# Every third batch of source rows selected by TensorE instead of gathered, in the second edge stage of a graph network

**Profiler page.** How to read it: one execution, slowest core, us unless ns; L and a number is a source line. 1 busy time by engine, 2 the same in 40 slices (tenths; PEclk the granted TensorE clock), 3 DMA queues, 4 the chain that set the end, 5 groups by cost and what they waited for, 6 DMA issues and landing times. The chain is left out here.

```text
span 6680.8 us, 97436 instructions
## 1 busy us (share of the span) xinstructions
PE 5060.9 (76%) x27199; PEld 3662.1 (55%) x27328; DVE 3969.6 (59%) x6382; ACT 1469.0 (22%) x7578; POOL 4199.4 (63%) x3386
## 2 busy tenths in 40 slices
PE   3988888888577777755777777857787877609998
PEld 2444444444455555545666666744454554409997
DVE  4877878786222222244455554556566666598997
ACT  1211211111000000001333333410000000007775
POOL 4888888884566666633666666636565655416775
PEclk7999999998556665555677777778898998859999
DMA  3333333331111111111111111123333333401111
GB/s 80 72 73 67 74 67 73 66 73 31 34 34 33 33 33 33 34 14 23 30 32 31 31 31 30 32 53 99 94 105 98 104 105 96 95 15 49 49 49 34
DMA packets 482312, 369.12 MB, mean 55 GB/s; under 512 B 354913, under 2 KB 377890, under 8 KB 482266
## 3 DMA queue, kind: packets, MB, share of 16 engines
q1 hardware_dynamic: 371363, 269.23, 14.5%
q0 software_dynamic: 104448, 94.21, 9.1%
q10 hardware_dynamic: 6454, 5.13, 0.2%
HBM read 332.64 MB, written 35.55 MB: 55 GB/s over the span
## 5 line engine op out<-in xcount | busy, mean ns | idle before, releaser
L777 POOL DMA_INDIRECT edge_src_rows<-table_wh,edge_gather_idx x816 | 1259.5, 1544 | 273.7 <-issue 271.4
L797 PE MATMUL edge_sums_ps<-edge_onehot_src,edge_halves 128*128 128x512 bf16 (+1 forms) x5583 | 1178.1, 370 | 174.6 <-DVE edge_onehot_src L874 95.7
L1031 DVE TENSOR_TENSOR layers_accT<-layers_accT,edge_sums_ps 64x128 f32 (+1 forms) x1632 | 360.7, 280 | 1446.3 <-DMA edge_dst_row<-in_dst_row 672.7
L689 POOL DMA_INDIRECT edge3a_src_rows<-table_h,edge3a_gather_idx x816 | 802.6, 984 | 619.5 <-issue 239.3
L689 POOL DMA_INDIRECT edge_cat<-table_hn,edge_gather_idx x816 | 828.4, 1015 | 493.1 <-issue 239.9
L689 POOL DMA_INDIRECT edge_src_rows<-table_h,edge_gather_idx x816 | 820.8, 1006 | 483.4 <-issue 250.7
L797 PEld LDWEIGHTS edge_sums_ps<-edge_onehot_src,edge_halves 128*128 128x128 f16 x5712 | 528.8, 103 | 805.8 <-issue 197.5
L1393 PE MATMUL edge3a_z_ps<-Wz,edge3a_both_ends_t 128*128 128x396 f32 x1632 | 693.1, 572 | 302.4 <-DVE edge3a_terms L1474 231.3
L874 DVE TENSOR_SCALAR edge_onehot_src<-layer_node_row,edge_src_col,edge_magnitude 128x3136 bf16<-128x3136 f16 x816 | 881.1, 1082 | 0.0
L1474 DVE SCALAR_TENSOR_TENSOR edge3a_terms<-edge3a_z_ps,att_z 128x792 f32<-128x792 f32 x408 | 387.7, 977 | 504.6 <-remote 293.1
L1393 PEld LDWEIGHTS edge3a_z_ps<-Wz,edge3a_both_ends_t 128*128 128x128 f32 x1632 | 329.4, 213 | 608.8 <-DVE edge3a_terms L1474 297.4
(11 more groups left out here) (286 smaller groups left out, 7277.3 us busy)
## 6 DMA issues: line engine op xcount, KB each, us to landing
edge_dst_row<-in_dst_row SPq DMA_DIRECT2D x102, 512.0 KB
edge3a_dst_row<-in_dst_row SPq DMA_DIRECT2D x102, 512.0 KB
edge_window<-table_wh SPq DMA_DIRECT2D x816, 32.0 KB
edge_edge_attr<-in_ea SPq DMA_DIRECT2D x102, 256.0 KB
edge3a_window<-table_h SPq DMA_DIRECT2D x816, 32.0 KB
kept_rows<-edge3a_src_rows SPq DMA_DIRECT2D x102, 256.0 KB
edge3b_src_rows<-kept_rows SPq DMA_DIRECT2D x102, 256.0 KB
edge_src_rows<-table_wh,edge_gather_idx POOLq DMA_INDIRECT x816
```

The source lines that it names most:

```text
L689: nc.gpsimd.indirect_dma_start(self.slot(h, j), None, self.table[:, :], bass.IndirectOffsetOnAxis(ap=self.idx[h][:, j:j + 1], axis=0)).the ...
L777: nc.gpsimd.indirect_dma_start(g[q][:, j, :], None, k.t_wh[:, :], bass.IndirectOffsetOnAxis(ap=idx[q][:, j:j + 1], axis=0)).then_inc(gathe ...
L797: mm = pe.matmul(acc[:, i, 0:w], halves[q][:, j, :, :].rearrange("p a d -> p (a d)"), ring[j % RING][:, o:o + w], start=first, stop=False)
L1031: dve.tensor_tensor(acc, acc, ps[0:rows, j, :], ALU.add).then_inc(added[j], 1)
```

**Timings so far.**

- time, median of 3 runs: 6646.62 us (6643.88 to 6675.2)
- the profiled execution's own time: 6682.57 us
- its span in the profile: 6680.8 us
- busy: PE / DVE / ACT / POOL: 5060.9 / 3969.6 / 1469.0 / 4199.4 us
- mean granted clock of PE, as a share of the full one: 0.79
- matmuls of `edge1` (line 1073), first and last start: 1711.1 and 2918.9 us

**Task.**

```python
h = jnp.maximum(_layernorm(x, axis=-1), 0.0)
# _L1_gnn_ref(h, edge_index, edge_attr_32, We, be, W1, b1, W2, b2, eps_gin, gamma, beta)
msg = jax.nn.relu(h[src] + edge_attr @ We + be)      # one row of 64 for each edge
aggr = jax.ops.segment_sum(msg, dst, num_segments=N)
y = (1.0 + eps_gin) * h + aggr
y = jax.nn.relu(y @ W1 + b1) @ W2 + b2
y = jnp.where(y >= 0, y, 0.2 * y)
# then a layer norm with gamma and beta
x = x + y_normed
```

**Change tried.** Three batches make a group, 34 groups in all. GpSimd gathers the first two batches of a group as before. The third is selected on the chip: the node stage leaves h, times 4096, as two half-precision parts (high and low, side by side) in an SBUF table of 26 blocks of 128 nodes; the source numbers of the 1024 edges of the batch are loaded to all partitions as float16; for each of the 26 blocks VectorE writes a one-hot of 128 nodes x 1024 edges, and TensorE multiplies the block of the table with it in two matmuls of 512 columns, all 26 into one PSUM buffer. ScalarE copies that to SBUF, and a float32 matmul with `stacked` adds the two parts, turns the tile round and scales it back. The 26 blocks of the next group are spread over the three batches of the present one. The table in HBM now holds h alone, and be comes in as a 33rd row of We against a row of ones. The last group has no third batch, since 101 batches hold all the edges.

```diff
+USED = -(-E // ROWS)
+GROUPS = BATCHES // 3
@@ setup
+        run_i = c.sb("src_run_i", [P, TILES], I32)
+        run_h = c.sb("src_run_h", [P, TILES], F16)
...
+                sp.wait_ge(run_ready, 1)
+                sp.dma_start(k.t_src.rearrange("n e -> (n e)").rearrange("(p e) -> p e", p=P), run_h[:, :]
+                             ).then_inc(run_stored, 16)
+                sp.wait_ge(run_stored, 16)
...
+                pool.iota(k.node_col[:, :], pattern=[[1, NB]], base=-MID, channel_multiplier=NB, **exact)
...
+                dve.tensor_scalar(run_h[:, :], run_i[:, :], float(-MID), None, ALU.add).then_inc(run_ready, 1)
@@ node1
-                sp.wait_ge(hb_ready, 1)
-                sp.dma_start(k.t_h.rearrange("(p b) d -> p b d", p=P), k.t1[:, :, :]).then_inc(stored, 16)
+                sp.wait_ge(h_ready, 1)
+                sp.dma_start(k.t_h.rearrange("(p b) d -> p b d", p=P), k.h[:, :, :]).then_inc(stored, 16)
                 sp.wait_ge(stored, 16)
+                act.wait_ge(h_ready, 1)
+                act.activation(k.h16[:, :, 0:D], k.h[:, :, :], ACT.Copy, scale=LIFT).then_inc(hi_ready, 1)
-                dve.tensor_tensor(k.t1[:, :, :], k.h[:, :, :], rows_over(k.be[:, :], NB),
-                                  ALU.add).then_inc(hb_ready, 1)
+                dve.sem_inc(h_ready, 1)
+                dve.wait_ge(hi_ready, 1)
+                dve.scalar_tensor_tensor(k.h16[:, :, D:2 * D], k.h[:, :, :], LIFT, k.h16[:, :, 0:D], ALU.mult,
+                                         ALU.subtract)
@@ edge1
+    RING = 13
+    PART = [(0, 9), (9, 18), (18, NB)]
...
+        ea = [c.sb(f"edge_attr{p}", [33, ROWS]) for p in range(3)]
+        srcb = [c.sb(f"src_everywhere{v}", [P, ROWS], F16) for v in (0, 1)]
+        ring = [c.sb(f"onehot_src{r}", [P, ROWS], F16) for r in range(RING)]
+        rowsT = c.sb("src_rows_t", [P, ROWS])
+        rowsTp = c.ps("src_rows_t_ps", [P, ROWS])
...
+                def numbers(gi, v):
+                    wait_past(sp, hot_ready, NB * (gi - 1))
+                    sp.dma_start(srcb[v][:, :], k.t_src[bass.ds(3 * gi + 2, 1), :].to_broadcast([P, ROWS])
+                                 ).then_inc(srcb_loaded[v], 16)
...
-                ga.loop(nc, pool)
+                def body(u):
+                    for v in (0, 1):
+                        gi = 2 * u + v
+                        for p in (0, 1):
+                            pool.wait_ge(idx_loaded[p], 16 * (gi + 1))
+                            wait_past(pool, m_ready, 3 * gi + p - 2)
+
+                            pool.sem_inc(gate, 1)
+                            for j in range(B):
+                                nc.gpsimd.indirect_dma_start(
+                                    g[p][:, j, :], None, k.t_h[:, :],
+                                    bass.IndirectOffsetOnAxis(ap=idx[p][:, j:j + 1], axis=0)
+                                    ).then_inc(gathered[p], 16)
...
+                def select(gi, b0, b1):
+
+                    for b in range(b0, b1):
+                        if b == 0:
+                            wait_past(pe, rowsT_ready, gi)
+                        pe.wait_ge(hot_ready, NB * gi + b + 1)
+                        for o in (0, 512):
+                            mm = pe.matmul(rowsTp[:, o:o + 512], k.h16[:, b, :], ring[b % RING][:, o:o + 512],
+                                           start=(b == 0), stop=(b == NB - 1))
+                        mm.then_inc(hot_used, 1)
+
+                def messages(gi, v, p):
+                    n, h = 3 * gi + p, (v + p) % 2
+                    wait_past(pe, msg_ready, n - 1)
+                    pe.wait_ge(ea_loaded[p], 16 * (gi + 1))
+                    if p < 2:
+                        pe.wait_ge(gathered[p], 16 * B * (gi + 1))
+                        pe.matmul(m[h][:, :, :], k.ident[:, :], g[p][:, :, :], start=True, stop=False)
+                        for j in range(B):
+                            mm = pe.matmul(m[h][:, j, :], ea[p][:, j * P:(j + 1) * P], k.We[:, :],
+                                           start=False, stop=(j == B - 1))
+                    else:
+                        pe.wait_ge(rowsT_ready, gi + 1)
+                        for j in range(B):
+                            pe.matmul(m[h][:, j, :], rowsT[:, j * P:(j + 1) * P], k.stacked[:, :],
+                                      start=True, stop=False)
+                            mm = pe.matmul(m[h][:, j, :], ea[p][:, j * P:(j + 1) * P], k.We[:, :],
+                                           start=False, stop=True)
+                    mm.then_inc(m_ready, 1)
+
+                def sums(gi, v, p):
+                    n, h = 3 * gi + p, (v + p) % 2
+                    pe.wait_ge(msg_ready, n + 1)
+                    pe.wait_ge(oh_ready, n + 1)
+                    wait_past(pe, added[B - 1], n - 1)
...
+                pe.wait_ge(prepared, 3)
+                select(0, 0, NB)
+                messages(0, 0, 0)
+                messages(0, 0, 1)
+                sums(0, 0, 0)
+
+                def body(u):
+                    for v in (0, 1):
+                        gi = 2 * u + v
+                        for p in range(3):
+                            b0, b1 = PART[p]
+                            one = (gi, v, p + 1) if p < 2 else (gi + 1, 1 - v, 0)
+                            two = (gi, v, 2) if p == 0 else (gi + 1, 1 - v, p - 1)
+                            ahead = live(3 * gi + 5)
+                            if ahead:
+                                select(gi + 1, b0, b0 + 3)
+                            if live(3 * gi + p + 1):
+                                sums(*one)
+                            if ahead:
+                                select(gi + 1, b0 + 3, b0 + 6)
+                            if live(3 * gi + p + 2):
+                                messages(*two)
+                            if ahead:
+                                select(gi + 1, b0 + 6, b1)
...
+                def relu(gi, v, p):
+                    n, h = 3 * gi + p, (v + p) % 2
+                    act.wait_ge(m_ready, n + 1)
+                    wait_past(act, sums_ready, n - 1)
+                    act.activation(msg[h][:, :, :], m[h][:, :, :], ACT.Relu).then_inc(msg_ready, 1)
+
+                def take(gi):
+                    act.wait_ge(hot_used, NB * (gi + 1))
+                    wait_past(act, m_ready, 3 * gi)
+                    act.activation(rowsT[:, :], rowsTp[:, :], ACT.Copy).then_inc(rowsT_ready, 1)
...
+                def hot(gi, v, u, b):
+
+                    if b == 0:
+                        dve.wait_ge(srcb_loaded[v], 16 * (u + 1))
+                    wait_past(dve, hot_used, NB * gi + b + 1 - RING)
+                    dve.tensor_scalar(ring[b % RING][:, :], srcb[v][:, :], k.node_col[:, b:b + 1], None,
+                                      ALU.is_equal).then_inc(hot_ready, 1)
...
+                def body(u):
+                    for v in (0, 1):
+                        gi = 2 * u + v
+                        for p in range(3):
+                            n, h = 3 * gi + p, (v + p) % 2
+                            b0, b1 = PART[p]
+                            ahead = live(3 * gi + 5)
+                            if not live(n):
+                                continue
+                            dve.wait_ge(sums_ready, n + 1)
+                            if live(n + 2):
+                                onehot_of(n + 2, h)
+                            for j, base in enumerate(batch_starts(nc, k, DVE, n)):
+                                add(n, h, j, base)
+                                if ahead:
+                                    hot(gi + 1, 1 - v, u + v, b0 + j)
+                            if ahead and b0 + B < b1:
+                                hot(gi + 1, 1 - v, u + v, b0 + B)
+                by_groups(dve, body)
```

More of the change, by code:

```diff
@@ L121, in by_parity, with by_groups, live, batch_starts @@
         body(t, t % 2, t // 2)
+def by_groups(engine, body):
+    body(0)
+    with engine.Fori(1, GROUPS // 2 - 1) as u:
+        body(u)
+    body(GROUPS // 2 - 1)
+def live(n):
+    return not isinstance(n, int) or n < USED
+def batch_starts(nc, k, engine, n):
+    return nc.values_load_multi_w_load_instructions(
+        k.dst_i[0:1, bass.ds(n * B, B)], [engine], min_val=0, max_val=N,
+        skip_runtime_bounds_check_because="dst is a node's number, 0 to N - 1, or N in the padding")[1]
 def more(t, ahead):
@@ L160, in setup @@
     with Ctx(nc, "setup_") as c:
-        loaded, chain_s, pool_s, act_s, z_ready, soft_ready, done, x_loaded = c.sems(
+        loaded, chain_s, pool_s, act_s, z_ready, soft_ready, done, x_loaded, run_ready, run_stored = c.sems(
             "params_loaded", "dve_step", "pool_step", "act_step",
-            "softplus_arg_ready", "softplus_parts_ready", "fold_in_psum", "x_loaded")
+            "softplus_arg_ready", "softplus_parts_ready", "fold_in_psum", "x_loaded",
+            "src_numbers_ready", "src_numbers_stored")
```

(133 more changed lines are left out.)

**After the run.** The kernel needs nearly the same time, 0.43% more.

The kernel after takes 6688.73 us (median of 30 runs, 6652.5 to 6734.6), the one before 6655.9 us beside it: ratio 1.0043, 95% interval 1.0025 to 1.0061. It was forecast at 6510 us and faster; it is a little slower. The profiled execution took 6684.91 us.

A forecast was written before the change was run, and what follows sets the result against it. Gathers bound the second edge stage before, TensorE after: 16.7 us for batches, 12.5 selections, 2 turning instead of about 1, 1 waiting, 31 to 32 a group. 145 us saved, some 8 given back: 6510 us, range 6410 to 6640.

The forecast's parts named there:

- 145 us off the second edge stage: Second edge stage: 33 groups of 31 to 32 us plus 25 us for the ends, 1065 us against 34 x 35.6 = 1210.
- about 1 us of waiting for ScalarE: Second edge stage, each group: TensorE waits about 1 us while ScalarE empties the one PSUM buffer of selected rows.
- the sum: TensorE's time per group of three batches in the second edge stage: batches, selections, turning and wait, 31 to 32 us.
- The turning of the selected rows: Selected batch's messages: 16 records of 0.124 us, 2 us, in place of one identity matmul of about 1 us.
- selections (forecast 12.5): TensorE in each group: 52 half-precision matmuls at 0.240 us each, 12.5 us.
- messages and sums (forecast 17.7): TensorE per group: three batches at 16.7 us, plus 2 us of turning in place of an identity matmul of about 1.
- the assumed 0.90: TensorE's granted clock in the second edge stage: 0.90, as a busier TensorE held in the first stage, instead of 0.59.
- ten us a batch for issuing eight gathers, with TensorE close behind at 8.5 us: Second edge stage before: gathers bound it, undisturbed 0.95 + 0.30 us each; TensorE busy 8.5 us a batch at clock 0.59.
- 25 us a group: GpSimd's 16 gathers per group: 20 us undisturbed, estimated 25 us beside VectorE's one-hots.
- VectorE was no bound: VectorE per group: 26 one-hots at 0.36 to 0.4 us, 10 us beside the 8.7 it has, so no bound.
- Some 8 us for the table and its numbers: Setup and node stage: some 8 us of the saving given back for the table and its numbers.
- The forecast slower case: Second edge stage: TensorE's clock stays near 0.59, a group takes 47 us, the kernel about 7020 us; slower had chance 0.13.

**Why the prediction was wrong.**

The forecast was 145 us off the second edge stage by taking a third of its gathers away: 1065 us instead of 1210. The stage went from 1238 to 1261 us, and the kernel from 6655.9 to 6688.73 us.

**The main cause.** The change did make TensorE the bound, as forecast, but a group of three batches takes 37.6 us (median) and not 31 to 32. TensorE stands still in nearly every group until ScalarE has copied the selected rows out of their one PSUM buffer, and, the smaller loss, it makes the selected batch's messages in a slow order. With the copy moved to where TensorE has other work, and nothing else changed, the stage takes 1095 us instead of 1261 and the kernel 0.979 of the one before. With the order of those matmuls alone changed, the stage takes 1162 us and the kernel 0.988. Both together were not tried.

**The step that failed: "about 1 us of waiting for ScalarE".** This is what the sum allowed for ScalarE to empty that buffer. The wait is 3.8 us a group on average (116.5 us in 31 stops), and 4.4 us in a typical one. The copy itself is 1.02 us, as assumed. The rest is a late signal: ScalarE first takes the ReLU of the batch made just before, and the semaphore of that batch's matmuls rises 3.3 us after the start of the last of them on average and mostly 3.9, so ScalarE cannot start. This goes with GpSimd's gathers: 33 of the 34 late records fall into the last three of a run of eight or just behind them. With plain loads of the same size instead of gathers all 101 completions came within 0.43 us, the stop was 1.19 us, and the stage took 1151 us. The Trainium skill (Perfetto Trace Analysis, Tensor Engine Instruction) says that the profile computes a matmul's end, and that the semaphore is pushed only once PSUM has acknowledged the writes. The trace agrees that the two can lie apart: the last message record ends at 2326.57 us, its semaphore rises at 2330.28.

**A price that was too low: the messages of the selected batch.** The turning of the selected rows was put at 2 us for 16 records of 0.124 us, a price read where such matmuls follow one another; the 16 records of the edge attributes take 2 us more in a gathered batch. In the kernel after the two kinds take turns, with weights on 128 and on 33 rows, and in that turn the 32 records cost 5.8 us at the upper clock and 6.9 us a group on average. In two runs of one kind each they cost 3.8 us, and the stage was 99 us shorter.

**The sum, term by term.** Over 26 groups in the middle of the stage a group took 37.0 us on average. TensorE worked 14.5 us on selections (forecast 12.5) and 18.6 us on messages and sums (forecast 17.7), each record counted up to the start of the next, and stood still for 3.7 us (forecast 1). With every stretch reckoned by its granted clock the 33.1 us of work are 28.5 at the upper clock; the kernels with the copy moved and with plain loads both give 28.6. At the assumed 0.90 that is 31.7 us, against 30.2 in the sum. So of the 5.8 us by which the sum missed, an estimate from these rows gives some 2.7 to the stop, some 1.5 to work priced too low, mostly the selected batch's messages, and some 1.4 to a clock of 0.86 instead of 0.90 while TensorE worked.

**The clock.** For TensorE a granted clock of 0.90 was assumed, and 0.83 was granted over the stage. In a typical group the clock fell to its lower level with the stop, and for 6.8 us once more while TensorE was busy throughout. Without the stop the stage had 0.89. The Trainium skill (TensorE: Matmul & The Clock Gate, "What's actually happening") calls the throttled state the default, which activity releases. The kernel before with plain loads agrees: in 200 us in which TensorE was busy without a gap it had 1.00. The kernel with the copy moved does not settle it: in 200 us without a gap it had 0.92, and no run shows why.

**What bounded the stage before.** The prediction saw ten us a batch for issuing eight gathers, with TensorE close behind at 8.5 us. With plain loads in the kernel before a batch takes 4.9 us at a clock of 0.98, with TensorE busy for 503 of 514 us. So TensorE needs 4.9 us a batch, the 8.5 were those of a clock that is low in a stage full of waits, and the gathers cost some 7 us a batch. A selected batch costs TensorE far more than a gathered one: the records of a group add up to some 28.5 us at the upper clock (the estimate above), which leaves 28.5 - 2 x 4.9 = 19 us for it. That is why little room was left for losses: even without the stop and the lower clock three batches would go from 36 to 29 us.

**What held.** The issue of the gathers left the path, as forecast: GpSimd now waits 439.7 us for TensorE, and its gathers, put at 25 us a group, take about 16 x (1.11 + 0.30) = 22.6. VectorE was no bound, though a one-hot took 0.47 us and not 0.36 to 0.4. Some 8 us for the table and its numbers were forecast. The setup became 0.7 us longer and the node stage 1.7; the stage begins 7 us later, but its start lies anywhere from 1689 to 1698 us in the kernels with this code, so no run shows more than those 2.4 us. The forecast slower case, a clock that stays near 0.59, did not come. A group of about 31 us did come once the copy was moved (30.5 us), in part by terms that offset each other, since the slow order of the messages was still in it.

**What to carry to other kernels.**

When work moves to another engine, look for the place where its new work hangs on a single buffer, and put other work of that engine between filling the buffer and needing it again; here the same instructions in another order were worth 166 us of a 1261 us stage. Price a wait from the signal and not from the record: compare the start of the consumer with the end of the producer's record in the kernel before, where the ReLU already began up to 9.7 us after it. Price a matmul in the order in which it will stand; with two kinds of weights in turn the same 32 records took 5.8 us instead of 3.8 at the upper clock.

**What the runs showed of the hardware.**

- TensorE's completions can be signalled microseconds late during a run of GpSimd's indexed gathers: for the second batch of a group 3.3 us after the start of the last record on average, against 0.29 us with plain loads from SyncE or from GpSimd. In the kernel after, 33 of the 36 that fell between the start of the sixth of eight gathers and 0.5 us after the end of the eighth were over 1 us late, and one of the five before; with the copy moved, 2 of 64 that fell into the first five gathers were late. In the kernel before 37 of 78 were late there too, so the place in the run is not the whole condition. What holds the signals is open.
- A group's sixteen float32 matmuls (32 records) that alternate between 128 and 33 rows of weights took 5.8 us at the upper clock, in two runs of one kind 3.8 us: their records start 0.16 and 0.20 us apart in turn, and 0.11 us apart in a run.
- Held signals are let go at once: those of three groups of matmuls rose at 2330.28, 2330.32 and 2330.36 us, although the last records of the three start 0.43 us apart.
